# Rows stage: norms' products two blocks ahead in place of three, transposes ahead of the next norms' products

**Profiler page.** The page is one execution under the profiler, slowest core; times in us unless marked ns, Lnnn a source line. Parts: engine busy times, 40 slices in busy tenths (PEclk is TensorE's granted clock), DMA queues, the critical chain, the costliest instruction groups (busy, mean ns, idle before and its releaser), DMA issues.

```text
span 625.8 us, 25833 instructions; the slowest of 8 cores (622.8 to 625.8 us)
## 1 busy us (share of the span) xinstructions
PE 578.6 (92%) x10281; PEld 544.1 (87%) x10281; DVE 476.3 (76%) x1714; ACT 418.8 (67%) x1475; POOL 309.3 (49%) x653
## 2 busy tenths in 40 slices
PE   1997999999988977999999999999999999999964
PEld 1886888888877767999999999999999999999953
DVE  3768888888857997777777777777777877877785
ACT  6685878876746995545455454577777777777774
POOL 3586787776774441222222222255555455455453
PEclk9998999999999997999999999999999999999997
DMA  8610110010000000000000000000000000000005
GB/s 225 154 44 18 35 36 26 27 35 3 2 1 0 3 1 1 4 3 4 2 5 3 3 4 2 4 3 4 4 4 4 4 4 4 4 3 4 4 2 153
DMA packets 12410, 13.23 MB, mean 21 GB/s; under 512 B 1656, under 2 KB 11262, under 8 KB 12032
## 3 DMA queue, kind: packets, MB, share of 16 engines
q1 hardware_dynamic: 12288, 11.56, 6.8%
HBM read 9.20 MB, written 2.36 MB: 18 GB/s over the span
## 4 chain that ended last, share of the span: by engine, by line
PE 25%; issue 21%; POOL 12%; DVE 2%; POOLq 1%; ACT 0%
PE g L1456 13%; PE g L62 12%; POOL hid L1228 4%; POOL sums L1300 3%; POOL run L1319 3%; POOLq L77 1%; DVE inc L1655 1%; POOL part L1295 1%; PE g L1510 0%; DVE cpair L1565 0%; ACT sums L1402 0%; DVE hop L1574 0%; DVE cpair L1560 0%; DVE picked L1584 0%; DVE below L1664 0%
## 5 line engine op out<-in xcount | busy, mean ns | idle before, releaser
L1456 PE MATMUL g<-hop,whh 128*128 128x64 f16 x6000 | 199.5, 193 | 2.3 <-DVE hop L1570 1.8
L62 PE MATMUL g<-xr_words,wih 128*128 128x192 f16 (+3 forms) x2112 | 192.5, 244 | 2.0 <-PEq L106 2.0
L1456 PEld LDWEIGHTS g<-hop,whh 128*128 128x128 f16 x6000 | 189.0, 98 | 3.9 <-DVE hop L1570 2.3
L62 PEld LDWEIGHTS g<-xr_words,wih 128*128 128x128 f16 x2112 | 167.2, 98 | 2.2 <-issue 2.1
L1347 ACT ACTIVATE gi<-g 128x128 f32<-128x128 f32 x252 | 56.3, 275 | 100.4 <-PE g L1456 97.6
L1560 DVE SCALAR_TENSOR_TENSOR cpair<-gi 128x64 f32<-128x64 f32 x252 | 49.9, 226 | 71.3 <-ACT gi L1347 71.3
L1228 POOL TENSOR_TENSOR hid<-fo,tc 128x64 f32<-128x64 f32 x144 | 49.4, 364 | 104.8 <-ACT tc L1355 104.8
L1565 DVE TENSOR_TENSOR_SCAN cpair<-fo,cpair 128x128 f32<-128x128 f32 x252 | 93.2, 411 | 0.0
L1228 POOL TENSOR_TENSOR warm_h<-fo,tc 128x64 f32<-128x64 f32 x108 | 36.6, 357 | 114.6 <-ACT tc L1355 114.6
L1355 ACT ACTIVATE tc<-cpair 128x64 f32<-128x64 f32 x252 | 65.7, 261 | 30.7 <-DVE cpair L1565 23.8
L1350 ACT ACTIVATE fo<-g 128x128 f32<-128x128 f32 x252 | 73.9, 293 | 1.7
(11 more groups left out here) (180 smaller groups left out, 884.5 us busy)
## 6 DMA issues: line engine op xcount, KB each, us to landing
xc<-x SPq DMA_DIRECT2D x16, 256.0 KB, 2.6
out<-inc SPq DMA_DIRECT2D x9, 256.0 KB, 3.3
xr_words<-w_ih SPq DMA_DIRECT2D x1, 1024.0 KB
xr_words<-w_hh SPq DMA_DIRECT2D x1, 1024.0 KB, 8.9
wun_both<-w_spline SPq DMA_DIRECT2D x3, 256.0 KB, 5.6
rows<-txt SPq DMA_DIRECT2D x2, 256.0 KB, 8.4
ekT_both<-w_ih SPq DMA_DIRECT2D x1, 512.0 KB
squares<-w_qkv SPq DMA_DIRECT2D x1, 384.0 KB, 8.4
```

What stands on the lines that cost most here:

```text
L62: return pe.matmul(out[:, g, :, cols], wih[:, wp, kc, m, :], xr[:, xp, kc, l0:l0 + GROUP, k0 + cols.start:k0 + cols.stop], start=(opens an ...
L1456: last = pe.matmul(gates(s, half, m // 2)[:, m % 2, k, :], whh[:, part[0], kc, half * 4 + m, :], hop[:, par, part[1], kc, :], start=False, ...
```

**Starting point.**

| | before |
|---|---|
| median of 3 runs | 627.29 us (627.12 to 627.91) |
| the profiled execution, its own time | 627.74 us |
| its span, slowest core | 625.8 us |
| spans of the 8 cores | 622.8 to 625.8 us |
| granted TensorE clock, by core | 0.983 to 0.989 |
| busy, share of span: PE, DVE, ACT, POOL | 92%, 76%, 67%, 49% |

**Computes.**

```python
h = tokenizer(x)                       # silu and three sigmoids of x, projected to 256
h = concatenate([h, txt], axis=1)      # 4608 rows of 256
# attention: linear attention with 4 heads of 32, softmaxed q and k
u = rmsnorm(layernorm(h), g_pre)
q, k, v = split(u @ w_qkv)
context = softmax(k) @ v
h = h + rmsnorm((context @ q) @ w_out + b_out, g_out) + layernorm(h)
# feed-forward: an LSTM over the rows of layernorm(h), then prefix and suffix sums
h = h + lstm_with_sums(layernorm(h))
```

**Change tried.** In the token phase `AHEAD` goes from 3 to 2. ScalarE's loop then squares block j + 2 after the normed rows of block j, where it squared block j + 3. TensorE's loop multiplies block j + 2 by `cw`, and does so after the transposes of block j - 1 in place of before them. GpSimd's and VectorE's programs are unchanged. The `AHEAD` of the LSTM stage is another constant and stays 3.

```diff
-    AHEAD = 3
+    AHEAD = 2
...
             for j in range(1 - AHEAD, N + 1):
                 if 1 <= j + 1 < N:
                     out_rows(j + 1, cwg, p_yg, h1_ready, yg_psum)
-                if j + AHEAD < N:
-                    if j + AHEAD == 1:
-                        pe.wait_ge(qT_ready, C)
-                    out_rows(j + AHEAD, cw, p_y, sq_ready, y_psum)
                 if j == N - 1:
...
                     mm.then_inc(wT_psum, 1)
+                if j + AHEAD < N:
+                    if j + AHEAD == 1:
+                        pe.wait_ge(qT_ready, C)
+                    out_rows(j + AHEAD, cw, p_y, sq_ready, y_psum)
```

**After the run.** Slower: a run takes 1.0% more time than it did.

| | before | after |
|---|---|---|
| median | 627.44 us (4 runs, lowest 627.12) | 633.99 us (3 runs, 633.95 to 634.34) |
| ratio, 95% interval | | 1.0105 (1.0086 to 1.0125) |
| profiled execution, its own time | 627.74 us | 633.99 us |
| its span, slowest core | 625.8 us | 632.1 us |
| granted TensorE clock, by core | 0.983 to 0.989 | 0.979 to 0.987 |

What follows compares the result with a forecast made beforehand. VectorE and ScalarE bound the kernel, but a new GpSimd-ScalarE loop would set the pace: six 6.4 us turns after `rn` of block 2 at 199.6 put block 8 7.6 us later, nearly all reaching the end: 635.0 us, range 632.5 to 637.5.

Steps and rivals of the forecast that it cites:

- A loop closes between GpSimd and ScalarE and sets the pace: Token phase: GpSimd must wait for block j + 2's squares behind block j's normed rows; VectorE, ScalarE, TensorE need under 6.4 us.
- One turn costs 6.4 us: GpSimd and ScalarE, per block: 1.32, 3.51 and 1.35 us plus two hand-overs, against 4.94 us a block before.
- Three of its terms: `wrstd` start to normed rows' start 1.32 us, to last square's sum 3.51, `sumsq` start to `rn` end 1.35.
- the hand-overs: Two hand-overs in each turn of the GpSimd-ScalarE loop, estimated at about 0.1 us each.
- `rn` of block 8: GpSimd: six turns of 6.4 bring it to about 238.0 us, against VectorE's block 8 at 230.40 before, 7.6 later.
- `rn` of block 2: GpSimd: from `wshift` of block 0 at 194.64 us, 3.51, 1.35 and a hand-over bring it to 199.6.
- Most of the 2.55 us wait at block 1 goes: VectorE at the front: block 1's values' product no longer stands behind block 2's norms' product, saving most of 2.55 us.
- block 2 then waits for the loop: Front of the stage: after the gain at block 1, block 2 waits for the GpSimd-ScalarE loop; no size given.
- Nearly all of it reaches the end: After block 8 the same chain follows as before, so nearly all of the 7.6 us reaches the end.
- The way to the other side: Loop has unseen slack, VectorE keeps its pace and the front's 2.5 us stay: 624.8 us; chance of faster 0.04.

**Why the prediction was right.**

The main cause: with two blocks ahead, ScalarE squares block j + 2 right behind the normed rows of block j, and GpSimd, which works in a fixed order, cannot start the power for the variance of block j + 1 until it has had those squares. The ring of `wrstd`, `wshift`, normed rows, squares, `sumsq`, `rn` takes 6.25 us, against the 4.94 us that a block took before. Seven blocks at 1.31 us more are 9.2 us; 2.5 us gained at the front come off; 6.7 us are left, and 633.99 - 627.44 = 6.55 us was measured. Both paces are means. From block 1 to block 2 it took 3.81 us before and 6.25 after, which uses up the gain at the front; from block 5 to block 8 a block took 5.23 us before and 6.25 after. That the ring is the cause is shown three ways. With the constant changed alone, and TensorE's order left as it was, the kernel took 635.0 us. With the constant at two, TensorE's old order and ScalarE's squares ahead of its normed rows, the ring is open, a block takes 4.94 us and the kernel 625.3 and 626.5 us. With one GpSimd instruction of the ring left out, the clamp, the turn fell by 0.35 us and the kernel by 2.35.

Point by point:

- A loop closes between GpSimd and ScalarE and sets the pace: right. VectorE, which had started the row sums of blocks 5 to 8 without a gap, now waits 0.9 to 1.5 us in front of each from block 4 on, and each of these waits ends with GpSimd's `rn`.
- One turn costs 6.4 us: the measured turn is 6.25. Three of its terms, taken from the trace of before, were exact (1.32, 3.51 and 1.35 us). The term that was mis-sized is the hand-overs, put at about 0.1 us each as an estimate: the one from the last square to GpSimd took 0.09, but the one from `rn` to the next power took nothing, as both stand on the same engine (205.74 against an end at 205.77). Over six turns this is most of the miss.
- `rn` of block 8, and with it the row sums of block 8, comes at 238.0 us, 7.6 us later: the row sums came at 237.05, 6.65 us later. `rn` of block 2 was put at 199.6 us and ended at 199.53, so the miss is that of the turn.
- Most of the 2.55 us wait at block 1 goes, but block 2 then waits for the loop: right, block 1 started 2.5 us earlier and block 2 waited 2.46 us, so that it started at 199.56 us as against 199.63 before, and the gain was gone.
- Nearly all of it reaches the end: right, 6.65 us at block 8 and 6.55 us in the time.
- The way to the other side, that the pace stays and the 2.5 us are kept, did not happen here. It is what the kernel does when ScalarE's squares stand ahead of its normed rows: 4.94 us a block, and 625.3 and 626.5 us.
- TensorE's new order was given no part in the sum. With it alone, at three blocks ahead, the kernel took 627.95 us at 4.94 us a block. At two blocks ahead the old order took 635.0 us (633.87 to 636.19) and the new one 633.99 (633.95 to 634.34), both at about 6.25 us a block. So no part of it is seen.

The prediction of 635.0 us was 1.0 us high, and 0.95 us of that stood at block 8 already, most of it from the hand-overs.

In the Trainium skill, "TensorE: Matmul & The Clock Gate" (section "Architectural detail: the array is 16× 32×32, not 1× 128×128") says that the instruction queues of ScalarE and VectorE are strictly first in, first out, and GpSimd's as well, for each of its cores. The trace agrees: `wrstd` of a block had its variance 2.4 us ahead (written by 203.34, power started at 205.74) and stood behind the `sumsq` that waited for ScalarE.

The Trainium skill's "Perfetto Trace Analysis" (section "Identifying the Most-Contended Engine") has one look for the engine of the highest occupancy and improve that first. In the stage after the change that would be ScalarE, busy 30.88 of 37.00 us. Here that rule by itself shows only a part: ScalarE's normed rows and squares are 3.51 us of the 6.25 us turn, and making them shorter was not tried, but taking 0.35 us a block off GpSimd, busy 14.22 of 37.00, shortened the kernel by 2.35 us. Further advice on the same page of the Trainium skill (section "Optimization Strategy"), to find what ends the gaps on the chosen engine, does lead to the ring: ScalarE's gaps in front of the normed rows, 11.8 us in 9 waits, all end with GpSimd's `wshift`.

**What to carry to other kernels.**

When a look-ahead is shortened, write down the fixed order of every engine and look for a ring that passes through two of them: its turn is the sum of its members, and it sets the pace when that sum exceeds the busiest engine's work per block, however idle its members look (here 6.25 us, with GpSimd busy 14.22 of 37.00 us). A consumer whose order is not shortened along with the producer's (here GpSimd, which kept `rn` two blocks ahead) is a place where such a ring can close; shortening GpSimd's distance as well was not tried. Inside one engine's turn, try the work for the later block first, so that it does not stand behind a wait for the earlier one: the same two blocks of distance gave 635.0 us with the squares last and 625.3 and 626.5 us with the squares first.

**What the runs showed of the hardware.**

On core 0, and on none of the other seven, the first product of the stage ran slow in the profile of the changed kernel. The windows show it, with the granted clock in the last but two column:

```profile
181.50:182.65 1.15, 0.50 (x3) 0.10 (x2) 0.51 (x2) 0.00 (x0) 1.09 (x6) 1.00 0.00 0
182.65:184.50 1.85, 1.85 (x5) 1.48 (x6) 1.42 (x4) 0.00 (x0) 0.19 (x1) 0.56 0.04 9
184.50:186.25 1.75, 1.75 (x6) 1.27 (x5) 0.00 (x0) 0.00 (x0) 0.00 (x0) 0.50 0.00 0
186.25:190.00 3.75, 3.75 (x18) 2.90 (x17) 0.62 (x2) 1.84 (x9) 1.27 (x2) 1.00 0.00 0
```

A granted clock of 0.50 is the lower of the two levels, 1.2 GHz, and the eight matmuls took 3.60 us where they take 1.99 at a granted clock of 1.00. Between 180.00 and 182.65 us TensorE had been busy 1.08 us. That alone does not tell the cause: core 0 of the kernel before, which kept its 1.00, had been busy 0.80 of the 2.35 us ahead of the same product. In the changed kernel core 0 had reached the product 1.7 us earlier than there and lost 1.6 us in it, so its block 0 came at 189.38 us against 189.48. The slow product is no cause of the slower blocks behind it: the other seven cores, without it, show the same pace of about 6.25 us a block. Why the clock fell on that core alone stays open.
